# Sparse and dense attention layer: the items of a head laid out anew over its twenty units

## The chip, the cores and the metric

The kernel runs on one core of a Trainium2 chip. The metric is the device time of one execution in microseconds; the time before is the median of three runs.

## The reference

The layer takes x of shape (4, 2048, 256). First comes a full attention with 16 heads of 16 and a layer norm; then a routed branch (8 heads over 256 chosen tokens each) and a dense branch are added, and a second layer norm follows. The change is in the dense branch, which computes, for each of 4 batches and 8 heads of 64:

```
qkv = jnp.einsum('bth,hnd->bntd', X, wqkv)
Q, K, V = jnp.split(qkv, 3, axis=-1)
Q = _rope(Q, pos, N_ROT, BASE);  K = _rope(K, pos, N_ROT, BASE)
att = jnp.einsum('bnqd,bnkd->bnqk', Q, K) / jnp.sqrt(64)
att = jnp.where(causal, att, -jnp.inf)
AV = jnp.einsum('bnqk,bnkd->bnqd', jax.nn.softmax(att, axis=-1), V)
return AV.transpose(0, 2, 1, 3).reshape(b, t, NH_D * HP) @ wo
```

## The kernel before

The kernel has stages one after the other: projections and full attention (to about 4000 us), a norm, the choice of tokens, the routed branch, and from 4708 us on the dense branch, in which 32 heads are worked off, two to a pair, four pairs to a batch. Each engine walks the same list of steps in the same order (`run`, `pair_steps`), and does its own part of each step; semaphores join them. So the list is PE's order, and DVE's, ACT's, POOL's and SP's too, and an engine that waits at one step holds up all its later ones.

While a head's attention is computed, the next head is prepared. A head has 20 units (`NU`), one for each pair of key tiles of a quarter of 512 queries. For each unit the list has `scores` (PE: scores of 512 queries against two key tiles into one of two banks d_ps, L1577, L1578, on the diagonal also L1580; ACT: the exponential into one of four slots d_e, L1624; POOL: its addition into d_esum, L1501, L1508). In even units `values` of the two units before follow (PE, L1594). At a quarter's end come `half` and `join` (ACT and DVE take the values out, L1638, L1704) and `sum` (PE folds d_esum with ones, L1600; ACT copies it to d_rd, L1644). `inverse` is DVE's reciprocal of 128 columns of d_rd (L1711), four to a quarter, and `scale` is POOL's multiplication with it (L1520). Both are made for two heads together, so they stand in odd heads for quarters 0 to 2, and in the next pair's even head for quarter 3.

Between these stand the items of preparation (`preparation(e)`), which all go through a ring of two PSUM slots d_pm:
- `product` k (0 to 3): PE projects 512 tokens from d_xc (four matrix multiplications, L1547); DVE rotates them (L1667, L1668, which frees the slot, L1670, L1672). SP then loads the piece of d_xc after the next (L1415), as d_xc holds two.
- `split` k: ACT rounds to a high part (L1632), DVE takes the low part (L1681), and SP copies both to where PE reads them, with seven DMAs (L1451). Split k's cast waits until the copies of split k - 2 have landed. Two semaphores, one for even and one for odd k, tell of landings.
- `chunk` (40 a head): the scores of one tile of 128 queries against up to 512 keys, causal ones only (PE, L1557, L1558, on the diagonal L1560), of which DVE takes the row maximum (L1685). "c5/1" is tile 5 against keys 512 to 1023. The first chunk of tile 4k waits for split k's landing.
- `turn`: the maxima transposed (PE L1564, DVE L1697) and copied by two DMAs to d_lo (L1456), for which the next head's first scores wait.
- `out` (16 in even heads): the output projection of the pair before (PE, L1604) and DVE's addition to d_y (L1719). In three odd heads there are `stats` and `norm` of the batch before instead (L1725, L1738), which use no slot.

Of the kernel before, what the change touches and what calls it, by code (L numbers as in the profile page):

```python
# [16 lines left out]
TT = T // P  # L17
CH = 512
NCH = T // CH
# [1145 lines left out]
LASTU = [1, 5, 11, 19]  # L1165
ESLOTS = 4
PIECES = 4
# [5 lines left out]
def dense_branch(nc, d, out):  # L1173
# [4 lines left out]
    with ctx:  # L1178
# [71 lines left out]
        CHUNKS = [(t, c) for t in range(TT) for c in range(t // NCH + 1)]  # L1250
# [17 lines left out]
        def preparation(e):  # L1268

            todo = {u: [] for u in range(NU)}  # L1270
            for ch in range(NCH):
                todo[ch].append(("product", e, ch))
            for ch in range(NCH):
                todo[ch + 1].append(("split", e, ch))
            first, last = 4, 16
            for n in range(len(CHUNKS)):
                todo[first + n * (last - first + 1) // len(CHUNKS)].append(("chunk", e, n))
            todo[17].append(("turn", e, 0))
            return todo

        def pair_steps(first=False, outputs=True, norm=False, load=False, more=True):

            out = []
            for e in range(2):
                todo = preparation(e + 1) if e == 0 or more else {u: [] for u in range(NU)}
                if e == 0 and outputs:
                    for t in range(TT):
                        todo[6 + t * 11 // TT].append(("out", 0, t))
                if e == 1 and norm:
                    for t in range(TT):  # L1290
                        todo[t // 2].append(("stats", 0, t))
                        todo[t // 2 + 4].append(("norm", 0, t))
                if e == 1 and load:
                    todo[14].append(("y_in", 0, 0))
                if e == 0 or more:
                    out.append(("values_in", e + 1, 0))
                if more:
                    out.append(("weights_in", e + 2, 0))
                here = not (first and e == 0)
                for u in range(NU):  # L1300
                    out.append(("scores", e, u))
                    items = todo[u]
                    middle = (len(items) + 1) // 2 if u % 2 == 0 else len(items)
                    out += items[:middle]
                    if u == 0 and here:
                        out += [("values", e - 1, NU - 2), ("values", e - 1, NU - 1), ("half", e - 1, 3)]
                    elif u % 2 == 0 and u > 0:
                        out += [("values", e, u - 2), ("values", e, u - 1)]
                        if u - 1 in LASTU:
                            out.append(("half", e, LASTU.index(u - 1)))  # L1310
                    out += items[middle:]
                    if u == 1 and here:
                        out += [("join", e - 1, 3), ("sum", e - 1, 3)]
                    if u - 2 in LASTU:
                        out += [("join", e, LASTU.index(u - 2)), ("sum", e, LASTU.index(u - 2))]
                    if e == 0 and here:
                        if u in (2, 3):
                            out += [("inverse", -1, 3 * PIECES + 2 * (u - 2) + n) for n in range(2)]
                        if u == 4:
                            out.append(("scale", -1, 3))  # L1320
                    if e == 1:
                        for c in range(QUARTERS - 1):
                            if u - LASTU[c] in (3, 4):
                                out += [("inverse", 0, c * PIECES + 2 * (u - LASTU[c] - 3) + n) for n in range(2)]
                            if u - LASTU[c] == 5:
                                out.append(("scale", 0, c))
            return out

# [14 lines left out]
        def places(steps):  # L1343

            found, n = {}, 0
            for s in steps:
                if s[0] in SCOREK:
                    found[s] = n
                    n += 1
            return found  # L1350
        MIDDLE = pair_steps()
        PAIR_SCORES = count(MIDDLE, SCOREK)
        BEFORE = {(k, e - 2, u): n - PAIR_SCORES for (k, e, u), n in places(MIDDLE).items() if e == 1}

        def run(engine, step):
# [21 lines left out]
            def batch(b, n, first, last):  # L1377
                n = walk(pair_steps(first=first, outputs=not first, norm=not first, load=not first), dict(n, **head_of(b, 0)))
                for pr in range(1, PAIRS - 1):
                    n = walk(MIDDLE, dict(n, **head_of(b, pr)))  # L1380
                return walk(pair_steps(more=not last), dict(n, **head_of(b, PAIRS - 1)))
            n = dict(ring=0, scored=0, slot=0, bank=0)
            opening = [("values_in", 0, 0), ("weights_in", 0, 0), ("weights_in", 1, 0), ("y_in", -1, 0)]
            todo = preparation(0)
            for u in range(NU):
                opening += todo[u]
# [463 lines left out]
```

## Time and profile before

| | |
|---|---|
| time, median of 3 runs (lowest to highest) | 7539.5 us (7504.92 to 7575.89) |
| profiled execution | 7559.15 us, span 7557.3 us, mean granted clock 0.877 |
| PE busy | 6585.8 us, 87% of the span |
| DVE busy | 4980.8 us, 66% |
| ACT busy | 3235.6 us, 43% |
| POOL busy | 1856.1 us, 25% |

The profile is that of one execution. PE's busy time is that of matrix multiplications by their modelled ends, so the idle time before an instruction is what to read. The dense branch takes some 2850 us of the span; the rest isn't touched.

### The profile page before, as it was taken

To read this page: it belongs to the slowest core of one execution; us is meant where nothing else is said; L and a number is where in the kernel's file an instruction comes from. 1 tells how busy PE (TensorE), PEld (TensorE's weight loads), DVE (VectorE), ACT (ScalarE), POOL (GpSimd) and SP (SyncE) were. 2 spreads that over 40 slices of the span, in tenths; PEclk is the share of its full clock that TensorE was granted. 3 is DMA by queue.
4 is the path that set the end of the run, shared out by engine and by line. 5 is a ranking of instruction groups with operands and counts; after the bars stand their busy time and mean duration, and the time that the engine had idled before them with its cause. 6 is when DMAs were issued, how large, how long until landed. Compare 5 with 4: busy or idle time off the path is not lost. (4 is left out here: it accounts for less than half of the span.)

```text
span 7557.3 us, 103740 instructions
## 1 busy us (share of the span) xinstructions
PE 6585.8 (87%) x31272; PEld 3285.7 (43%) x31272; DVE 4980.8 (66%) x8970; ACT 3235.6 (43%) x3980; POOL 1856.1 (25%) x1290
## 2 busy tenths in 40 slices
PE   8699999999999999999998277788888888888888
PEld 4334444444444444444353155344444554544454
DVE  5487787777777778788625933566566556566665
ACT  2165566666666656666712033133322222332232
POOL 5300000000000000000011065355544444544455
PEclk9797898888888979899958677899999999999999
DMA  5311111111111111111024234422233223232221
GB/s 207 147 42 31 36 36 38 34 41 31 40 31 39 33 38 34 40 37 35 11 91 142 44 84 78 127 63 63 66 92 84 66 64 86 64 84 78 83 63 37
DMA packets 303481, 480.13 MB, mean 64 GB/s; under 512 B 99362, under 2 KB 177764, under 8 KB 284036
## 3 DMA queue, kind: packets, MB, share of 16 engines
q1 hardware_dynamic: 288516, 454.66, 20.6%
q0 software_dynamic: 14464, 18.97, 1.5%
q8 instruction: 293, 4.80, 0.3%
q14 instruction: 208, 1.70, 0.1%
HBM read 260.60 MB, written 109.08 MB: 49 GB/s over the span
## 5 line engine op out<-in xcount | busy, mean ns | idle before, releaser
L491 DVE TENSOR_REDUCE b_mx<-b_pm 128x1 f32<-128x512 f32 x4096 | 2554.2, 683 | 640.2 <-PE b_pm L423 639.2
L467 ACT ACTIVATE b_e<-b_ps 128x1024 f32<-128x1024 f32 x2048 | 1998.4, 1022 | 1303.7 <-PE b_ps L413 1285.7
L423 PE MATMUL b_pm<-b_k,b_q 48*128 48x512 f32 x4096 | 1658.0, 499 | 123.6 <-DMA b_v<-scratch_vs 59.8
L423 PEld LDWEIGHTS b_pm<-b_k,b_q 48*128 48x128 f32 x4096 | 763.8, 209 | 1587.3 <-DVE b_mx L491 1334.4
L413 PE MATMUL b_ps<-b_q,b_k 50*128 50x512 f32 x4096 | 1363.0, 471 | 33.0 <-issue 22.5
L441 PE MATMUL b_po<-b_e,b_v 128*32 128x512 f32 x8192 | 1257.7, 690 | 0.9 <-ACT b_e L467 0.6
L1624 ACT ACTIVATE d_e<-d_ps 128x1024 f32<-128x1024 f32 (+1 forms) x640 | 601.3, 940 | 1313.0 <-PE d_ps L1578 743.8
L1685 DVE TENSOR_REDUCE d_mx<-d_pm 128x1 f32<-128x512 f32 (+3 forms) x1280 | 742.4, 604 | 552.9 <-PE d_pm L1558 399.8
L1508 POOL TENSOR_TENSOR d_esum<-d_esum,d_e 128x1024 f32<-128x1024 f32 (+1 forms) x384 | 812.7, 2117 | 656.8 <-ACT d_e L1624 647.9
L597 POOL MEMSET c_ones<- 1x128 f32 x1 | 0.2, 194 | 3481.3 <-POOLq L235 3481.3
L1557 PE MATMUL d_pm<-d_ks,d_qq 128*128 128x512 f32 (+3 forms) x1280 | 556.1, 435 | 280.3 <-DVE d_mx L1685 275.8
L413 PEld LDWEIGHTS b_ps<-b_q,b_k 50*128 50x128 f32 x4096 | 693.9, 210 | 81.7 <-issue 32.5
L1577 PE MATMUL d_ps<-d_qq,d_ks 128*128 128x512 f32 (+1 forms) x1280 | 610.6, 477 | 3.6 <-DMA d_lo<-d_mt 3.4
L1594 PE MATMUL d_po<-d_e,d_v 128*64 128x512 f32 (+1 forms) x2560 | 577.7, 573 | 0.0
L1578 PE MATMUL d_ps<-d_lo,d_k 128*128 128x512 f32 (+1 forms) x1280 | 487.8, 381 | 0.0
L1558 PE MATMUL d_pm<-d_k,d_lo 128*128 128x512 f32 (+3 forms) x1280 | 483.8, 384 | 0.0
L1557 PEld LDWEIGHTS d_pm<-d_ks,d_qq 128*128 128x128 f32 x1280 | 261.0, 204 | 473.5 <-DVE d_mx L1685 388.3
L1501 POOL TENSOR_TENSOR d_esum<-d_e 128x1024 f32<-128x1024 f32 (+1 forms) x128 | 269.4, 2105 | 685.1 <-ACT d_e L1624 685.1
L1547 PE MATMUL d_pm<-d_xc,d_w 128*128 128x512 f32 x512 | 264.3, 642 | 100.3 <-DMA d_xc<-scratch_x1t 65.3
L1577 PEld LDWEIGHTS d_ps<-d_qq,d_ks 128*128 128x128 f32 x1280 | 256.2, 200 | 127.9 <-issue 65.0
L1667 DVE TENSOR_TENSOR d_f<-d_pm,d_cos 128x512 f32<-128x512 f32 x128 | 87.5, 684 | 316.7 <-PE d_pm L1547 316.3
L441 PEld LDWEIGHTS b_po<-b_e,b_v 128*32 128x32 f32 x8192 | 168.3, 113 | 280.7 <-issue 270.1
(171 smaller groups left out, 6680.5 us busy)
## 6 DMA issues: line engine op xcount, KB each, us to landing
d_xc<-scratch_x1t SPq DMA_DIRECT2D x128, 512.0 KB, 4.8
b_q<-scratch_qs SPq DMA_DIRECT2D x128, 256.0 KB
b_k<-scratch_ks SPq DMA_DIRECT2D x128, 256.0 KB
d_qq<-d_h SPq DMA_DIRECT2D x256, 128.0 KB
scratch_qs<-a_s SPq DMA_DIRECT2D x8, 2048.0 KB, 6.7
scratch_ks<-a_s SPq DMA_DIRECT2D x8, 2048.0 KB, 6.6
scratch_vs<-a_v SPq DMA_DIRECT2D x4, 4096.0 KB, 17.6
b_q<-scratch_qs SPq DMA_DIRECT2D x128, 128.0 KB
```

The costliest lines, as they stand in the source:

```text
L413: last = pe.matmul(PS[k % 2][:, c * CH:(c + 1) * CH], K[e % NB][rows, j * P:(j + 1) * P], Q[e % NB][rows, quarter * CH:(quarter + 1) * CH] ...
L423: pe.matmul(pm[:, :], Q[e % NB][rows, t * P:(t + 1) * P], K[e % NB][rows, c * CH:(c + 1) * CH], start=True, stop=True).then_inc(ring_ready, 1)
L441: last = pe.matmul(PO[g * VW:(g + 1) * VW, :], V[hv % NB][:, quad * 4 + g, :], E[:, (2 * k + g // 2) % PSLOTS, g % 2 * CH:(g % 2 + 1) * CH ...
L467: nc.scalar.activation(E[:, k % PSLOTS, :], PS[k % 2][:, :], ACT.Exp, scale=HD ** -0.5).then_inc(e_ready, 1)
L491: nc.vector.reduce_max(MX[:, t, c:c + 1], pm[:, :], AX.X).then_inc(ring_read, 1)
L1508: nc.gpsimd.tensor_tensor(ESUM[:, s0, :, x0:CH], ESUM[:, s0, :, x0:CH], E[:, k % ESLOTS, :, x0:CH], ALU.add).then_inc(esum_ready, 1)
L1557: pe.matmul(pm[:, 0:w], QQ[e % 2][:, tile], KS[e % 2][:, keys], start=True, stop=False)
L1577: pe.matmul(ps[:, odd, x0:CH], KS[e % 2][:, keys], QQ[e % 2][:, queries], start=True, stop=False)
L1578: last = pe.matmul(ps[:, odd, x0:CH], K1[e % 2][:, keys], LO[e % 2][:, queries], start=False, stop=not diag)
L1594: last = pe.matmul(PO[c % 2][odd * DD:(odd + 1) * DD, x0:CH], V[e % 2][:, 2 * m + odd, :], E[:, k % ESLOTS, odd, x0:CH], start=(m == 0), s ...
L1624: nc.scalar.activation(E[:, k % ESLOTS, :, x0:CH], PS[n["bank"]][:, :, x0:CH], ACT.Exp, scale=DD ** -0.5).then_inc(e_ready, 1)
L1685: nc.vector.reduce_max(MX[:, t, c:c + 1], pm[:, 0:w], AX.X).then_inc(ring_read, 1)
```

## The change

The places of items in the list change; no step is added or dropped. Products move from units 0, 1, 2, 3 to 0, 1, 3, 5, splits from 1, 2, 3, 4 to 1, 2, 4, 6. Chunks still fill units 4 to 16, but four in an even unit and two in an odd one (before about three in each), and in an even unit two stand between scores and values and two behind the values. Outs go from units 6 to 16 to units 7 to 19, mostly one a unit, ahead of the unit's chunks. Inverses are one a unit for four units instead of two a unit for two, and the scale follows one or two units later.

```
-            for ch in range(NCH):
-                todo[ch].append(("product", e, ch))
-            for ch in range(NCH):
-                todo[ch + 1].append(("split", e, ch))
-            first, last = 4, 16
+            for ch, u in enumerate((0, 1, 3, 5)):
+                todo[u].append(("product", e, ch))
+            for ch, u in enumerate((1, 2, 4, 6)):
+                todo[u].append(("split", e, ch))
+            pairs = [u for u in range(4, 17) for _ in range(2 - u % 2)]
             for n in range(len(CHUNKS)):
-                todo[first + n * (last - first + 1) // len(CHUNKS)].append(("chunk", e, n))
+                todo[pairs[n // 2]].append(("chunk", e, n))
...
                     for t in range(TT):
-                        todo[6 + t * 11 // TT].append(("out", 0, t))
+                        todo[(7, 8, 9, 10, 11, 12, 13, 14, 15, 16, 17, 17, 18, 18, 19, 19)[t]].append(("out", 0, t))
...
                     items = todo[u]
-                    middle = (len(items) + 1) // 2 if u % 2 == 0 else len(items)
+                    chunks = [s for s in items if s[0] == "chunk"]
+                    rest = [s for s in items if s[0] != "chunk"]
+                    items = rest[:1] + chunks[:2] + rest[1:2] + chunks[2:] + rest[2:]
+                    middle = len(items) if u % 2 else len(rest[:1] + chunks[:2])
                     out += items[:middle]
...
                     if e == 0 and here:
-                        if u in (2, 3):
-                            out += [("inverse", -1, 3 * PIECES + 2 * (u - 2) + n) for n in range(2)]
-                        if u == 4:
+                        if u in (2, 3, 4, 5):
+                            out.append(("inverse", -1, 3 * PIECES + u - 2))
+                        if u == 6:
                             out.append(("scale", -1, 3))
                     if e == 1:
                         for c in range(QUARTERS - 1):
-                            if u - LASTU[c] in (3, 4):
-                                out += [("inverse", 0, c * PIECES + 2 * (u - LASTU[c] - 3) + n) for n in range(2)]
-                            if u - LASTU[c] == 5:
+                            if u - LASTU[c] in (3, 4, 5, 6):
+                                out.append(("inverse", 0, c * PIECES + u - LASTU[c] - 3))
+                            if u - LASTU[c] == 7:
                                 out.append(("scale", 0, c))
```

## Rows read from the trace of the kernel before

**Rows 1.** The dense stage: window, length, busy time by engine, granted clock, DMA share, GB/s.

```profile
4790.00:7480.00 2690.00, 2338.32 (x9730) 1312.61 (x9728) 1643.81 (x2895) 799.02 (x995) 1319.36 (x726) 0.95 0.27 73
```

**Rows 2.** Groups of PE in that stage: busy, mean ns | idle before, what ended it.

```profile
L1557 PE MATMUL d_pm<-d_ks,d_qq 128*128 128x512 f32 x1248 | 539.1, 432 | 271.2 <-DVE d_mx L1685 268.6 <-DVE d_r L1668 1.3 <-DMA d_lo<-d_zero 1.3
L1547 PE MATMUL d_pm<-d_xc,d_w 128*128 128x512 f32 x496 | 251.6, 632 | 62.6 <-DMA d_xc<-scratch_x1t 62.6
L1564 PE MATMUL d_pm<-d_idf,d_np 128*128 128x128 f32 x32 | 10.1, 316 | 14.0 <-DVE d_np L1692 12.7
L1577 PE MATMUL d_ps<-d_qq,d_ks 128*128 128x512 f32 x1246 | 595.5, 478 | 3.4 <-DMA d_lo<-d_mt 3.4
```

**Rows 3.** Timeline of PE, even head: start, duration, instruction, idle before.

```profile
6003.00 1.88 PE L1547 MATMUL d_pm<-d_xc,d_w 128*128 128x512 f32 x4
...
6008.64 1.98 PE L1547 MATMUL d_pm<-d_xc,d_w 128*128 128x512 f32 x4 [1.97 <-DMA d_xc<-scratch_x1t]
6010.55 1.51 PE L1594 MATMUL d_po<-d_e,d_v 128*64 128x512 f32 x8
...
6013.03 1.88 PE L1547 MATMUL d_pm<-d_xc,d_w 128*128 128x512 f32 x4
...
6016.70 0.30 PE L1557 MATMUL d_pm<-d_ks,d_qq 128*128 128x128 f32 x1
...
6017.50 1.94 PE L1594 MATMUL d_po<-d_e,d_v 128*64 128x512 f32 x8
6023.83 0.69 PE L1557 MATMUL d_pm<-d_ks,d_qq 128*128 128x384 f32 x1 [4.39 <-DVE d_mx L1685]
...
6029.15 0.50 PE L1557 MATMUL d_pm<-d_ks,d_qq 128*128 128x512 f32 x1 [0.33 <-DVE d_mx L1685]
```

**Rows 4.** Timeline of DVE on product 1 of that head.

```profile
6004.92 0.69 DVE L1667 TENSOR_TENSOR d_f<-d_pm,d_cos 128x512 f32<-128x512 f32 x1 [1.17 <-PE d_pm L1547]
...
6005.53 0.74 DVE L1668 STREAM_SHUFFLE d_r<-d_pm 128x512 f32<-128x512 f32 x1
6006.31 1.52 DVE L1670 TENSOR_TENSOR d_r<-d_r,d_sin 128x512 f32<-128x512 f32 x1
```

**Rows 5.** Timeline of SP: first and last of split 0's seven DMAs, last of split 1's.

```profile
6009.19 1.17 SPq L1451 DMA_DIRECT2D d_qq<-d_h  x2
...
6012.95 0.65 SPq L1451 DMA_DIRECT2D d_lo<-d_zero  x1
...
6018.69 0.64 SPq L1451 DMA_DIRECT2D d_lo<-d_zero  x1
```

**Rows 6.** Timeline of ACT: the casts of splits 2 and 3.

```profile
6014.74 0.62 ACT L1632 CAST d_h<-d_f 128x512 fp32r<-128x512 f32 x1 [0.34 <-DMA d_lo<-d_zero]
...
6022.11 0.62 ACT L1632 CAST d_h<-d_f 128x512 fp32r<-128x512 f32 x1 [3.95 <-DMA d_lo<-d_zero]
```

**Rows 7.** Timeline of PE in the odd head after it: its four larger waits.

```profile
6096.98 3.64 PE L1547 MATMUL d_pm<-d_xc,d_w 128*128 128x512 f32 x4 [2.02 <-DMA d_xc<-scratch_x1t]
...
6111.95 0.44 PE L1557 MATMUL d_pm<-d_ks,d_qq 128*128 128x384 f32 x1 [2.54 <-DVE d_mx L1685]
...
6116.23 0.50 PE L1557 MATMUL d_pm<-d_ks,d_qq 128*128 128x512 f32 x1 [1.52 <-DVE d_mx L1685]
...
6131.95 0.50 PE L1557 MATMUL d_pm<-d_ks,d_qq 128*128 128x512 f32 x1 [1.45 <-DVE d_mx L1685]
```

**Rows 8.** Windows as in rows 1: behind the 4.39 us wait, and what follows.

```profile
6021.90:6028.70 6.80, 4.87 (x17) 3.59 (x17) 2.86 (x6) 1.21 (x2) 1.31 (x2) 0.50 1.01 258
6028.70:6096.90 68.20, 62.91 (x271) 36.41 (x270) 36.10 (x69) 20.16 (x24) 34.05 (x19) 1.00 0.09 26
```

**Rows 9.** Groups of DVE in the stage, columns as in rows 2.

```profile
L1685 DVE TENSOR_REDUCE d_mx<-d_pm 128x1 f32<-128x512 f32 x1248 | 724.2, 604 | 545.1 <-PE d_pm L1558 394.4 <-PE d_pm L1560 144.4
L1711 DVE RECIPROCAL d_rd<-d_rd 128x128 f32<-128x128 f32 x240 | 210.7, 919 | 0.8
L1719 DVE TENSOR_TENSOR d_y<-d_pm,d_y 128x256 f32<-128x256 f32 x240 | 100.8, 421 | 131.0 <-PE d_pm L1604 130.4
```

## The prediction

> **What bounds the kernel now.** I read the page first, then the stretches, then the instructions of one pair of heads. The dense stage proper, from the end of its opening to its last head, is 2690 us long, and the mean granted clock in it is 0.95 [rows 1]. PE is the busiest engine with 2338 us, so at most some 352 us (4.7% of the span) are idle PE time there; DVE with 1644 us and POOL with 1319 us are far from full. PE's idle time stands ahead of three lines [rows 2]: 271.2 us before the chunks (L1557), nearly all ended by DVE's row maxima, 62.6 us before the projections (L1547), all ended by the load of d_xc, and 14.0 us before the turn. 31 heads are prepared in this stretch: 11.2 us for each.
>
> Where these lie shows in one pair. In the head at 6000 us (even, it has the "out" items), PE waits 1.97 us for d_xc before product 2 and 4.39 us before chunk c2 of row tile 2 [rows 3]. DVE's row maxima didn't make that second wait: they stand in DVE's order behind split 3, whose cast on ACT waited 3.95 us for split 1's copies to land [rows 6]; these went through SP, which needs about 0.63 us for each of the seven DMAs of a split, from 6009.2 for split 0 and to 6019.3 for split 1 [rows 5]. The rest is the ring of two: a third chunk in a row waits for the first one's maximum, 0.33 us in the row shown; this head has nine such waits of 0.24 to 0.54 us, 3.3 us together. With 0.8 before the turn that is 10.5 us. In the odd head at 6089 us there are 2.02, 2.54 and 1.52 us, two of 1.45 and 1.33 behind a pair of reciprocals [rows 7], three small ones (0.9), 0.8 before the turn and 0.6 before the next scores: 11.1 us. A stall costs twice: during 6021.9 to 6028.7, behind the 4.39 us, the granted clock is 0.50, that is 1.2 GHz, while it is 1.00 (2.4 GHz) in the 68 us after it [rows 8].
>
> **The change, part by part.** The work is the same: no instruction is added or taken away, only places in the order.
>
> *Product 2 from unit 2 to 3, product 3 from 3 to 5.* Product 2's d_xc load arrives at 6008.6. In the new order the values 0/1 and scores 3 stand before it (1.44 and 1.04 us), and PE gets there at 6006.7 + 2.5 = 6009.2. The wait of 1.97 is gone. SP has the same DMAs; up to split 0 its order is unchanged, then split 1's seven stand before the load for the next head, which isn't needed for a head's length.
>
> *What is late next: chunk c0 of row tile 0.* It reads split 0's copies. PE reached it at 6016.70 [rows 3]; without the 1.97 wait and without product 3's 1.71 in front it gets there at 6013.0. The copies' chain is untouched: product 1 done at 6004.7, DVE on it and on split 0 from 6004.92 [rows 4], SP from 6009.19 to 6013.6 [rows 5], landed by 6014.74, when the cast that waits for them goes [rows 6]. So a new wait of 1.7 us; worked the same way 2.0 us in the odd head. Bounds: 0.5 us, if DVE's 1.52 us multiplication takes 0.69 as its others do, and 4 us, if split 0 lands as late as split 1 did (2.8 us after its last issue instead of 1.1).
>
> *Split 2 in unit 4, split 3 in unit 6.* Split 3's cast now comes about 12 us after split 1's DMAs went out and doesn't wait: the 4.39 (odd head: 2.54 and part of 1.52) is gone. Split 2's cast takes the place, but waits only until 6014.7, DVE's subtraction ends at 6016.1, the maxima of c0 and c1 at 6016.8, and PE's values 2/3 (1.87 us [rows 3]) last until 6017.2: hidden. Split 1 lands 4.5 us after split 0 by SP's pace, at 6019.3 to 6022.1; PE reaches chunk tile 4 behind product 3 at about 6020.9: 0 to 1.2, I take 0.
>
> *Product 3 in front of c4/0 and c4/1.* c4/1 needs product 3's slot: read after multiplication and shuffle, 1.6 us behind PE's end (DVE 6004.92 to 6006.27 for a product done at 6004.72 [rows 4]); c4/0 covers 0.47, so a wait of 1.2. Then c5/0 needs c4/0's maximum, behind the whole product (3.0: 0.2 to start and four operations of some 0.7) and 0.69: PE has done c4/0, the wait, a short c4/1 and scores 6 by 2.85, so 0.9; then DVE has an inverse (0.92 [rows 9]) and split 3 before c5/0, so 0.25 before c6. Together 2.35 us, all new. Bounds 1 and 4.5.
> The multiplication by d_sin takes 1.52 us in the row shown, where the one by d_cos takes 0.69 [rows 4]. The Trainium skill (GPSIMD Engine Reference, Specifications) says that GpSimd and VectorE share their path to the SBUF and contend when the VectorE instruction has two SBUF inputs; product 3's last two operations are such. By that rule up to 1.6 us come on top in each head, as POOL adds up in unit 5 what ACT has just written, and the sum would be some 50 us smaller.
>
> *Chunks in pairs.* An even unit now has two, the values (1.87), two; an odd one two. Between scores (0.95) and chunk pairs (0.94) PE takes 4.7 us for six chunks from values to values, DVE at most 6 x 0.69 = 4.1 (mean of all widths 0.60 [rows 9]): no third chunk waits. In even heads an "out" goes before the pair, three ring items in a row again, but the last waits for the out's short addition (0.42 [rows 9]): about 0.23 in each of ten units, 2.3 us against 3.3. In odd heads one inverse a unit (0.92) fits beside two or four chunks; I take 0.8 us for all against 3.7 now (0.9 + 1.45 + 1.33). This part alone is worth 1.0 and 2.9 us.
>
> *Turn and the end of a head.* c15/2 and c15/3 both stand behind the values as the last did: 0.8 stays. In odd heads an inverse comes between the maximum and the copy of d_mt, up to 0.6 later; the next scores wait for its copy now and then (3.4 us in all [rows 2], of them 0.6 in the odd head shown). I take 0.8 for odd heads, as good as unchanged. In even heads four outs move there: slack grows.
>
> *Reciprocals and scales* shift by one to two units; the outs that read them stand 20 units on. Nothing. *Opening:* chunks of tile 0 come before product 3, with nothing else to do: 0 to 6 us, I take 3.
>
> **Sum.** Even head: 1.7 + 2.35 + 2.3 + 0.8 = 7.2 against 10.5. Odd: 2.0 + 2.35 + 0.8 + 0.8 + 0.8 = 6.8 against 11.1. The mean of 3.8 us for 31 heads: -118 us. Clock: 0.95 over 2690 us is some 260 us at half speed, which costs about 110 us of work. The 1.7 to 2 us stall at c0 is as long as the one for d_xc and will bring as many low stretches as that did; those behind the 4.39 and 2.5 us go. I take half: -50. Opening +3. In all -165 us: 7559 (the profiled execution's time) becomes 7394. The median of the runs is 20 us under the profiled one, so 7375.
>
> **The rivals.**
> *B, the clock gives nothing back.* The idle time falls by 118, but low stretches stay as frequent, as the remaining waits of 1 to 2 us in units 4 to 6 suffice. 7559 - 115 - 20 = 7424. For it: in the odd head the clock fell right behind the wait of 2.02; against it: the 68 us with nine waits of under 0.6 had a clock of 1.00 [rows 8].
> The Trainium skill (TensorE: Matmul & The Clock Gate, A second HAM failure mode: psum-queue depth-cycling) says that frequent micro-idles between groups of matmuls make the clock swing; the 1.00 of the long stretch speaks against it for waits of this size; by it B would be the likeliest.
> *C, the stall only moves.* SP's fourteen DMAs for splits 0 and 1 set the pace from product 1 to tile 4, and PE waits at c0 and c4 for what it waited for elsewhere; with stretched DVE operations 9.5 us a head remain. 31 x 1.7 = 53: 7559 - 53 - 20 = 7486. For it: SP's pace [rows 5]; against it: the paired reciprocals and third chunks go in any case.
> *D, slower.* Split copies land 3 us later than reckoned (split 1's did lag by 2.8 us behind its last issue). Then PE waits 4.5 at c0 and 3 at c4/0, at the head of its queue with values and scores behind, plus 2.35 and the rest 4: 14 us against 11.2, and both stalls bring low stretches (2.2 us more than now). 31 x 5 = 155: 7559 + 155 - 20 = 7694. It decides from about 1.5 us later landing on. Against it: split 0 landed 1.1 us after its issue.
> *E, much better.* c0 hardly waits and the clock stays up: idle under 5 us a head, 31 x 6.2 = 190, and 80 from the clock: 7559 - 270 - 20 = 7269. For it: PE has 13% of the stage idle and no engine is full; against it: c0 has its cover taken away.
> That the order doesn't change on the engines isn't possible: each walks the same list.
>
> **How the numbers follow.** Forecast -165 (-130 to -200): 0.44; B 0.16; C 0.18; D 0.08; E 0.14. A measurement of this kernel tells 1%, 75 us, from no change: the forecast, B and E are faster, C within: 0.73 faster, with a share of C within 1% 0.19, slower 0.08. The range leaves out D and the far half of E, and takes in C and the spread of the runs: 7300 to 7495.
>
> **What would show it.** In the trace after: no wait for d_xc before product 2; a new one of 1.5 to 2.5 us before c0 of tile 0, ended by the copies' landing; one of 1.2 and one of 0.9 around c4/1 and c5/0; no waits behind pairs of reciprocals; the L1557 idle time at 150 to 190 us instead of 271; a clock of 0.97 or more in the stage. Wrong it is if waits of 4 us appear at c0 or c4/0, or if the clock stays at 0.95.

## The result, and the profile after

| | before | changed |
|---|---|---|
| median of the runs on one chip (lowest to highest) | 7555.75 us (7504.92 to 7575.89, 4 runs) | 7272.68 us (7239.65 to 7320.76, 4 runs) |
| profiled execution, span | 7557.3 us | 7303.3 us |
| the dense stage, first to last turn | 2670.9 us | 2424.1 us |
| idle PE time in it | 348 us | 165 us |
| time in it at a granted clock of 0.5 | 249 us | 89 us |

The changed kernel takes 0.9635 of the time before (95% interval 0.9592 to 0.9678). The forecast was 7375 with a range from 7300 to 7495; the median of 7273 lies below it. The direction and most of the mechanism hold, the size doesn't. The ratios here and below leave out an execution that is over 1.5% above the fastest one of its kernel; of the profiled executions these are e1's and e11's. Of the 254 us between the two profiled spans 247 lie in the stage from the transposition of the first head's maxima to that of the last, 7 outside it. (The medians are 283 us apart: the changed kernel's profiled execution is 32 us above its median.)

The transpositions of the turns, all of them: count, then first and last start; first the kernel before, then the changed one.

```profile
L1564 PE MATMUL d_pm<-d_idf,d_np x32: 299/316/330, 4797.0 to 7467.9; 128*128 128x128 f32 x32
```

```profile
L1567 PE MATMUL d_pm<-d_idf,d_np x32: 300/316/331, 4788.4 to 7212.5; 128*128 128x128 f32 x32
```

The changed kernel's lines are 3 higher. The stage as a window, with the columns of [rows 1], and PE groups of it (from 4790 to 7220 us), with those of [rows 2]:

```profile
4788.40:7212.50 2424.10, 2259.03 (x9646) 1247.36 (x9646) 1669.53 (x2876) 791.29 (x988) 1308.11 (x719) 0.98 0.31 81
```

```profile
L1560 PE MATMUL d_pm<-d_ks,d_qq 128*128 128x128 f32 (+1 forms) x1240 | 557.3, 450 | 142.1 <-DMA d_lo<-d_zero 58.0 <-DVE d_mx L1688 43.0 <-DVE d_r L1671 32.4
L1550 PE MATMUL d_pm<-d_xc,d_w 128*128 128x512 f32 x496 | 234.4, 595 | 1.0 <-DVE d_mx L1688 1.0
L1567 PE MATMUL d_pm<-d_idf,d_np 128*128 128x128 f32 x31 | 9.8, 316 | 18.0 <-DVE d_np L1695 18.0
L1580 PE MATMUL d_ps<-d_qq,d_ks 128*128 128x512 f32 x1242 | 574.2, 463 | 4.0 <-DMA d_lo<-d_mt 3.5 <-ACT d_e L1627 0.5
```

The 62.6 us that the projections waited for d_xc [rows 2] are gone; the 1.0 left was ended by a row maximum. The chunks' 271.2 us are 142.1, and what ends them is another: the landing of the copies (58.0), the row maxima (43.0 instead of 268.6) and product 3's slot (32.4).

The even head that answers to [rows 3], on PE's timeline (start, duration, instruction, idle before):

```profile
6043.67 1.88 PE L1550 MATMUL d_pm<-d_xc,d_w 128*128 128x512 f32 x4
...
6049.39 0.33 PE L1560 MATMUL d_pm<-d_ks,d_qq 128*128 128x128 f32 x1 [1.79 <-DMA d_lo<-d_zero]
...
6055.56 1.88 PE L1550 MATMUL d_pm<-d_xc,d_w 128*128 128x512 f32 x4
6056.88 0.80 PE L1560 MATMUL d_pm<-d_ks,d_qq 128*128 128x512 f32 x1
...
6058.89 0.33 PE L1560 MATMUL d_pm<-d_ks,d_qq 128*128 128x128 f32 x1 [0.97 <-DVE d_r L1671]
...
6061.06 0.73 PE L1560 MATMUL d_pm<-d_ks,d_qq 128*128 128x512 f32 x1 [0.68 <-DVE d_mx L1688]
```

Product 2 (6043.67) and product 3 (6055.56) wait for nothing. The three waits are those of the forecast: c0 for split 0's landing, c4/1 for product 3's slot, c5/0 for the maxima behind its rotation. Behind these no wait over 0.15 us follows up to the 0.53 before this head's turn, where the head of [rows 3] had nine from 0.24 to 0.54.

SP's pace is unchanged [rows 5], some 0.65 us for a copy: the last DMA of splits 0 and 1, and on ACT the cast of split 2, which shows split 0's landing, and that of split 3, which doesn't wait any more [rows 6].

```profile
6047.57 0.66 SPq L1454 DMA_DIRECT2D d_lo<-d_zero  x1
...
6052.09 0.63 SPq L1454 DMA_DIRECT2D d_lo<-d_zero  x1
```

```profile
6049.37 0.62 ACT L1635 CAST d_h<-d_f 128x512 fp32r<-128x512 f32 x1 [0.56 <-DMA d_lo<-d_zero]
...
6061.49 0.61 ACT L1635 CAST d_h<-d_f 128x512 fp32r<-128x512 f32 x1
```

Windows behind the waits of 0.97 and 0.68 us and up to the next low stretch, with the columns of [rows 1]: as in [rows 8], 1.2 GHz for a few us, then 2.4 GHz for a head's length.

```profile
6061.20:6064.60 3.40, 3.40 (x11) 1.77 (x13) 2.49 (x5) 0.90 (x2) 1.71 (x1) 0.50 0.21 55
6064.70:6146.40 81.70, 74.99 (x320) 41.29 (x316) 53.88 (x109) 24.17 (x30) 41.90 (x23) 1.00 0.27 72
```

### The profile page after: what moved, and what is told of

It is laid out like the page before. It is cut to its first block and busy times, and to the rows that moved or that the text cites. A ratio compares the mean times of both kernels' runs of the same rounds, so it can differ in the third digit from the quotient of the medians.

```text
span 7303.3 us, 103748 instructions
## 1 busy us (share of the span) xinstructions
PE 6518.1 (89%) x31272; PEld 3233.2 (44%) x31272; DVE 5018.0 (69%) x8970; ACT 3233.6 (44%) x3980; POOL 1854.8 (25%) x1290
## 5 line engine op out<-in xcount | busy, mean ns | idle before, releaser
L423 PE MATMUL b_pm<-b_k,b_q 48*128 48x512 f32 x4096 | 1637.3, 492 | 127.8 <-DMA b_v<-scratch_vs 60.1
L413 PE MATMUL b_ps<-b_q,b_k 50*128 50x512 f32 x4096 | 1342.9, 465 | 39.0 <-issue 29.2
L441 PE MATMUL b_po<-b_e,b_v 128*32 128x512 f32 x8192 | 1240.1, 681 | 0.9 <-ACT b_e L467 0.6
L1560 PE MATMUL d_pm<-d_ks,d_qq 128*128 128x512 f32 (+3 forms) x1280 | 576.3, 451 | 153.3 <-DMA d_lo<-d_zero 62.8
L1580 PE MATMUL d_ps<-d_qq,d_ks 128*128 128x512 f32 (+1 forms) x1280 | 591.1, 462 | 4.3 <-DMA d_lo<-d_mt 3.5
L1597 PEld LDWEIGHTS d_po<-d_e,d_v 128*64 128x64 f32 x2560 | 159.2, 139 | 288.7 <-issue 224.3
L1550 PE MATMUL d_pm<-d_xc,d_w 128*128 128x512 f32 x512 | 245.1, 602 | 39.1 <-DMA d_w<-in_wd 34.8
```

The source lines that it names most:

```text
L413: last = pe.matmul(PS[k % 2][:, c * CH:(c + 1) * CH], K[e % NB][rows, j * P:(j + 1) * P], Q[e % NB][rows, quarter * CH:(quarter + 1) * CH] ...
L423: pe.matmul(pm[:, :], Q[e % NB][rows, t * P:(t + 1) * P], K[e % NB][rows, c * CH:(c + 1) * CH], start=True, stop=True).then_inc(ring_ready, 1)
L441: last = pe.matmul(PO[g * VW:(g + 1) * VW, :], V[hv % NB][:, quad * 4 + g, :], E[:, (2 * k + g // 2) % PSLOTS, g % 2 * CH:(g % 2 + 1) * CH ...
L1560: pe.matmul(pm[:, 0:w], QQ[e % 2][:, tile], KS[e % 2][:, keys], start=True, stop=False)
L1580: pe.matmul(ps[:, odd, x0:CH], KS[e % 2][:, keys], QQ[e % 2][:, queries], start=True, stop=False)
L1597: last = pe.matmul(PO[c % 2][odd * DD:(odd + 1) * DD, x0:CH], V[e % 2][:, 2 * m + odd, :], E[:, k % ESLOTS, odd, x0:CH], start=(m == 0), s ...
```

## The experiments

The runs' times wander by 1% or more, and in the profiled ones the granted clock of the stages ahead of the dense one accounts for it: over the seventeen executions the time at a granted clock of 0.5 ahead of the dense stage ran from 1379 us (e10) to 1840 us (e11), and the stage's start moved with it, from 4725 to 4886 us (0.36 us for each us, with a correlation of 0.99). So beside the ratio each experiment is read by its dense stage, from the first turn to the last, split in three: idle PE time; clock, half of the busy time at a granted clock of 0.5; and the rest, the work. The three are sums over the trace's records.

| kernel | ratio to before (95%) | stage | idle | clock | work |
|---|---|---|---|---|---|
| before | 1 | 2671 | 348 | 106 | 2216 |
| changed | 0.9635 (0.9592 to 0.9678) | 2424 | 165 | 42 | 2217 |
| e14 changed again | 0.9654 (0.9598 to 0.9710) | 2419 | 173 | 28 | 2219 |
| e1 products and splits alone | 0.9964 (0.9922 to 1.0006) | 2664 | 331 | 100 | 2232 |
| e2 chunk pairs alone | 0.9781 (0.9685 to 0.9877) | 2578 | 251 | 99 | 2228 |
| e3 reciprocals alone | 0.9892 (0.9815 to 0.9970) | 2631 | 323 | 90 | 2219 |
| e4 outs alone | 0.9996 (0.9957 to 1.0035) | 2639 | 338 | 100 | 2201 |
| e5 all but products and splits | 0.9783 (0.9748 to 0.9819) | 2516 | 242 | 77 | 2197 |
| e6 all but chunk pairs | 0.9826 (0.9761 to 0.9891) | 2570 | 252 | 106 | 2213 |
| e7 all but reciprocals | 0.9787 (0.9762 to 0.9812) | 2491 | 208 | 60 | 2223 |
| e10 all but outs | 0.9724 (0.9658 to 0.9790) | 2466 | 177 | 51 | 2238 |
| e8 values first in unit 4 | 0.9548 (0.9518 to 0.9579) | 2379 | 125 | 36 | 2219 |
| e9 and product 3 behind chunks | 0.9621 (0.9580 to 0.9662) | 2410 | 143 | 43 | 2224 |
| e11 e8, product 3 before the values | 0.9600 (0.9549 to 0.9651) | 2404 | 149 | 26 | 2228 |
| e12 e11 and norms apart | 0.9674 (0.9619 to 0.9729) | 2416 | 162 | 25 | 2229 |
| e13 changed, half the addition | 0.9630 (0.9578 to 0.9683) | 2411 | 157 | 50 | 2204 |
| e15 e8, norms apart, d_y later | 0.9614 (0.9553 to 0.9675) | 2378 | 132 | 26 | 2220 |

The two executions of the changed kernel say how well the columns repeat: idle within 8 us, clock within 15, work within 3, stage within 5. They are only two.

### One part alone

e1 has the first lines of the change and nothing else:

```
+  for ch, u in enumerate((0, 1, 3, 5)):
+      todo[u].append(("product", e, ch))
+  for ch, u in enumerate((1, 2, 4, 6)):
+      todo[u].append(("split", e, ch))
```

> The kernel before with products in units 0, 1, 3, 5 and splits in 1, 2, 4, 6 only. Theory T (each part takes away the waits that stand in the trace of before at its place, and the parts add up): the d_xc waits (2.0 us a head) and the 4.4 and 2.5 us behind split 3 go, waits of 1.8, 1.0 and 0.7 us as in the changed kernel come, so about 2 us of idle PE time a head less (60 us) and 40 us from the clock: 0.987, 100 us faster. Idle before L1547 under 5 us. Rival R (the ring's third chunks set PE's pace, the stalls only move): at most 30 us faster, 0.996 or above.

Theory T is wrong here by its size: 7 us of the stage, and a ratio that could be none. e1's PE groups and its timeline in an even head, first on PE, then on DVE:

```profile
L1557 PE MATMUL d_pm<-d_ks,d_qq 128*128 128x128 f32 (+1 forms) x1239 | 537.6, 434 | 313.1 <-DVE d_mx L1685 226.2 <-DMA d_lo<-d_zero 56.6 <-DVE d_r L1668 30.1
L1547 PE MATMUL d_pm<-d_xc,d_w 128*128 128x512 f32 x496 | 242.3, 612 | 0.9 <-DMA d_xc<-scratch_x1t 0.9
```

```profile
6024.68 0.33 PE L1557 MATMUL d_pm<-d_ks,d_qq 128*128 128x128 f32 x1 [1.78 <-DMA d_lo<-d_zero]
6030.48 0.44 PE L1557 MATMUL d_pm<-d_ks,d_qq 128*128 128x384 f32 x1 [1.81 <-DVE d_mx L1685]
6035.69 0.33 PE L1557 MATMUL d_pm<-d_ks,d_qq 128*128 128x128 f32 x1 [0.97 <-DVE d_r L1668]
6037.87 0.50 PE L1557 MATMUL d_pm<-d_ks,d_qq 128*128 128x512 f32 x1 [1.68 <-DVE d_mx L1685]
```

```profile
6027.81 1.75 DVE L1711 RECIPROCAL d_rd<-d_rd 128x128 f32<-128x128 f32 x2
6029.48 0.62 DVE L1681 TENSOR_TENSOR d_l<-d_f,d_h 128x512 fp32r<-128x512 f32 x1
6030.14 0.62 DVE L1685 TENSOR_REDUCE d_mx<-d_pm 128x1 f32<-128x128 f32 x2
```

The d_xc wait is gone, but c2 waits 1.81 us since DVE has two reciprocals in unit 3 ahead of split 2's subtraction and the maxima, and the third chunk of unit 5 (c5/0) waits 1.68 us, as it follows c4/1 directly, with no scores between. The first goes with the reciprocals one a unit: it isn't there in e6, which has them so, and is 1.25 us in e7, which has them in pairs. The second shrinks with two chunks in an odd unit: 1.66 us in e6, 0.69 in e7.

e2 has the chunks' places and the order within a unit alone:

```
+  pairs = [u for u in range(4, 17) for _ in range(2 - u % 2)]
+  todo[pairs[n // 2]].append(("chunk", e, n))
+  items = rest[:1] + chunks[:2] + rest[1:2] + chunks[2:] + rest[2:]
```

> The kernel before with the chunks' places (four in even units, two in odd) and the order scores, two chunks, values, two chunks only. Theory T: third-chunk waits go (3.3 us in even heads, 0.9 in odd), the d_xc waits and those behind split 3 stay: about 2 us a head, 65 us, nothing from the clock: 0.991. Rival R (the pairs carry nearly the whole gain): 150 us or more faster, 0.980 or below.

93 us of the stage, nearly all idle time (348 to 251). T gave 65, R 150 or more: T's kind, half as much again. e3 has the reciprocals one a unit alone (the change's last two hunks).

> The kernel before with one reciprocal a unit instead of two only. Theory T: the waits of 1.3 to 1.5 us behind pairs of reciprocals in odd heads shrink, four of them (1.52, 1.45, 1.33 and part of 2.54), but the third-chunk waits stay: 2 to 2.5 us in each of 16 odd heads, 35 us and 5 from the clock: 0.995. Rival: they only spread into four smaller waits of the same sum, 1.000.

40 us, as expected, but split otherwise: 25 us of idle time and 17 of clock, where 35 and 5 were expected. e4 has the outs' places alone (the change's line with the sixteen units).

> The kernel before with the outs one a unit from unit 7 to 19 only, in the old order within a unit. Theory T: an out in every unit behind three chunks adds small waits in some and takes them in others, four outs leave the chunk units: 0 to 15 us faster, 0.998 to 1.000. Rival (the outs crowd the ring): 40 us or more faster, as four of 56 ring items leave the crowded units of even heads.

The ratio shows nothing; its interval just reaches 32 us. The profiled stage is 32 us shorter, between the theory's 0 to 15 and the rival's 40, but only 10 us of it are idle time, 15 are in the work column.

### One part taken out

e5 is the changed kernel with products in units 0 to 3 and splits in 1 to 4.

> The changed kernel with products back in units 0 to 3 and splits in 1 to 4. Alone, the products' move brought 0.4% and 7 us of the stage, where the changed kernel has 75 us more than the sum of its parts alone. Theory I (the products' move pays only together with the chunk pairs, since product 3's rotation then has scores between it and the next chunk's maximum): the 2.0 us for d_xc and 2.5 to 4.4 us at chunk c2 return, the waits at c0, c4/1 and c5/0 go, about 3 us a head with the clock: 80 to 95 us slower than the changed kernel, 0.975 of before. Rival (the move is worth nothing in either surrounding, the rest is clock and chance): 0.965.

Theory I holds: 92 us of the stage, though alone the same move brought 7. The waits are back where they stood before:

```profile
L1560 PE MATMUL d_pm<-d_ks,d_qq 128*128 128x128 f32 (+1 forms) x1234 | 547.9, 444 | 158.5 <-DVE d_mx L1688 148.2 <-DMA d_lo<-d_zero 1.1 <-DVE d_r L1671 0.9
L1550 PE MATMUL d_pm<-d_xc,d_w 128*128 128x512 f32 x483 | 233.6, 607 | 61.8 <-DMA d_xc<-scratch_x1t 61.8
```

e6 has the chunks back in the old places and order.

> The changed kernel with the chunks back at about three a unit in the old order within a unit. Theory I (the parts help each other: with three chunks in a row the third stands behind product 3's rotation or a reciprocal, whatever their place): 93 us that the pairs bring alone and 60 more, 150 us slower than the changed kernel, 0.983 of before. Rival (the parts add up): 93 us slower, 0.976.

146 us, against 93 alone: as theory I expected. e7 has the reciprocals back in pairs.

> The changed kernel with the reciprocals back in pairs. Theory T (a pair of reciprocals holds the ring for 1.8 us, and pairs of chunks leave only 0.3 to 0.8 us of slack outside the values): two waits of about 1 us in units 5, 8 and 9 of odd heads: 30 us slower than the changed kernel, 0.968 of before. Rival (the values between the chunk pairs, 1.9 us, cover a pair of reciprocals): 0 to 5 us, 0.964.

67 us, against 40 alone; theory and rival were both too low. Here the pair in unit 3 stands in front of the maxima of unit 4 again, the case that e1 shows, and the even heads are 3 us longer too (median 82.0 instead of 78.9 us from turn to turn). e10 has the outs back in units 6 to 16.

> The changed kernel with the outs back in units 6 to 16, one or two a unit. Theory: an out costs PE no wait as long as it stands alone ahead of a pair of chunks; where two stand in a unit the second goes between chunks and values, and DVE's addition of 0.42 us is hidden too: 0 to 15 us slower than the changed kernel, 0.964 to 0.966 of before. Rival (the four outs moved past the chunks carry part of the gain, 0.2 us each and more crowded units): 40 us, 0.969.

41 us of the stage: the rival's figure, not the theory's. And again idle time shows only 12 of them; 21 are in the work column.

### Waits that the idle time doesn't show

An out goes ahead of two chunks; the second of these needs the out's slot. e13 takes nothing but half of DVE's addition away:

```
-  nc.vector.tensor_tensor(Y[:, k, :], pm[:, 0:C], Y[:, k, :], ALU.add).then_inc(ring_read, 1)
+  nc.vector.tensor_tensor(Y[:, k, 0:P], pm[:, 0:P], Y[:, k, 0:P], ALU.add).then_inc(ring_read, 1)
```

> The changed kernel with DVE's addition of an out over 128 of 256 columns (half of the dense branch's sum is left out); PE's work is the same. Theory W (behind an out the second chunk waits for the addition, 0.2 us that the next matrix multiplication's weight load spends and PE's idle time doesn't show): the addition takes about 0.13 us less, 240 times: 15 to 30 us less in the stage, about 0.003 under the changed kernel, while PE's idle time hardly falls; the weight loads' wait for d_y (L1560 for L1722, 72 us) falls below 45. Rival (a wait that PE's idle time doesn't show costs nothing): no difference in the stage, under 8 us.

> The changed kernel itself again. Both: 0.9635 of before within its interval, the stage within 10 us of 2424.

The stage is 8 to 13 us shorter, short of W's 15 and at the edge of the rival's 8, as this execution had 8 to 22 us more of clock loss. Idle time and work together fall from 2382 (2391 in the repetition) to 2361 us, 20 to 30 us; the whole runs don't tell them apart (7271.64 us against 7276.43 on the same chip). Heads that ran wholly at the full clock leave the clock out: from turn to turn an even head took 78.75 us (median of 9) in the changed kernel, 78.78 (10) in its repetition and 77.40 (7) in e13. That is 1.4 us a head or 20 us for fifteen, and only 0.3 of the 1.4 is idle time. The waits of PE's weight loads for that addition show the rest (total, number, longest), first in the changed kernel's repetition, then in e13:

```profile
PEld d_pm L1560 <- DVE d_y L1722: 73.5, 150, 0.6
PE d_pm L1560 <- DVE d_y L1722: 0.5, 3, 0.2
```

```profile
PEld d_pm L1560 <- DVE d_y L1722: 53.4, 150, 0.5
```

150 waits of half a microsecond for the out's slot, and PE's own idle time has 0.5 us of them: the multiplication before is still counted as busy. They cost PE time all the same: e13's weight loads wait 20 us less, and the even heads are shorter by as much. Such waits stand in the work column. W's 45 was a little low (53.4), and the idle time fell more than it had it, but the kind is right.

In e10, where two outs share many units, this row has 225 waits and 105 us. In heads that ran at the full clock in both kernels an even head of e10 is 4.7 us longer than one of the changed kernel (8 heads), an odd one 2.6 shorter (5 heads, without the stage's first odd one, where no out stands behind the turn): 2.1 us a pair, of which 0.7 are idle time. The other 1.4 make 21 us in fifteen pairs, e10's surplus in the work column.

### Beyond the changed kernel

e8 lays unit 4 out as scores, values, c0 to c3, split 2.

```
                     middle = len(items) if u % 2 else len(rest[:1] + chunks[:2])
+                    if u == 4:
+                        items, middle = chunks + rest, 0
```

> The changed kernel with unit 4 laid out as scores, values, four chunks, split 2 last. Theory C (the 1.8 us before c0 are the landing of split 0's copies, 58 us in the stage, which the values can cover): the wait falls to under 0.5 us, 45 us of idle time and 10 to 20 us by the clock: 0.956 of before. Rival (four chunks in a row wait for maxima what c0 saved): 1.4 us come back at c2, 0.963.

Theory C holds for the idle time: 45 us of the stage, 40 of them idle. Of its 10 to 20 us of clock the column shows 7 against the changed kernel's first execution and none against its second. e8's chunk group, and the place in its timeline where c0 stood waiting:

```profile
L1562 PE MATMUL d_pm<-d_ks,d_qq 128*128 128x128 f32 (+1 forms) x1240 | 550.2, 444 | 102.5 <-DVE d_mx L1690 55.1 <-DVE d_r L1673 27.7 <-DMA d_lo<-d_zero 10.2
```

```profile
6056.59 1.94 PE L1599 MATMUL d_po<-d_e,d_v 128*64 128x512 f32 x8
6058.66 0.33 PE L1562 MATMUL d_pm<-d_ks,d_qq 128*128 128x128 f32 x1
...
6060.19 0.44 PE L1562 MATMUL d_pm<-d_ks,d_qq 128*128 128x384 f32 x1 [0.66 <-DVE d_mx L1690]
```

The values cover the landing; c2 then waits 0.66 us as a third chunk in a row. At 0.9548 this beats both kernels; its interval (0.9518 to 0.9579) ends just below those of the changed kernel's two sets of runs, which begin at 0.9592 and 0.9598.

e9 also puts product 3 behind the chunks of unit 5, split 3 behind those of unit 6, and moves the reciprocal out of unit 5.

```
+  if u in (5, 6):
+      items, middle = chunks + rest, 2 if u == 6 else len(items)
...
-  if u in (2, 3, 4, 5):                 # even heads' reciprocals
+  if u in (2, 3, 4, 6):
...
+  at = ((4, 6, 7, 8), (9, 10, 11, 12), (14, 15, 16, 17))[c]      # odd heads'
```

> As the one with the values first in unit 4, and product 3 behind the chunks of unit 5, split 3 behind those of unit 6, no reciprocal in unit 5. Theory P (the waits of 1.0 and 0.7 us at c4/1 and c5/0 are for product 3's slot and its rotation ahead of maxima in DVE's order): both go, at most 0.2 stays: 1.4 us a head, 43 us, another 5 by the clock: 0.949 of before, 7165 to 7190 us. Rival (the rotation of 3 us and split 3 then stand before the maxima of unit 6 and PE waits at c6 instead): 0.956.

e11 instead puts product 3 in unit 6 right before the values and split 3 at the end of unit 7; unit 6 then has three chunks.

```
-  for ch, u in enumerate((0, 1, 3, 5)):   # products
+  for ch, u in enumerate((0, 1, 3, 6)):
-  for ch, u in enumerate((1, 2, 4, 6)):   # splits
+  for ch, u in enumerate((1, 2, 4, 7)):
...
+  units = [u for u, m in zip(range(4, 17), (4, 2, 3, 2, 4, 2, 4, 2, 4, 2, 4, 3, 4)) for _ in range(m)]
...
+  if u == 6:
+      items, middle = chunks[:1] + rest[:1] + chunks[1:] + rest[1:], 2
+  if u == 7:
+      items, middle = chunks + rest, 2
```

> As the one with the values first in unit 4, and product 3 in unit 6 right before the values, split 3 at the end of unit 7, chunks 4, 2, 3, 2, 4, ... 3, 4 a unit. Theory P (the waits of 1.0 and 0.7 us around product 3 are its slot, 1.6 us, and its rotation, 3.0 us, and the values, 1.9 us, with the scores behind them cover both): 1.3 us a head less than with the values first alone, 40 us and 5 by the clock: 0.949 of before. Rival (as when product 3 stood behind the chunks of unit 5, the wait goes to the maxima after it): 0.955 or more.

Theory P fails in both: 2410 and 2404 us where e8 has 2379. Nor does the wait mainly go to the maxima of the next unit, as the rival had it. The groups of e9, then of e11:

```profile
L1565 PE MATMUL d_pm<-d_ks,d_qq 128*128 128x128 f32 (+1 forms) x1240 | 539.5, 435 | 99.1 <-DMA d_lo<-d_zero 40.9 <-DVE d_mx L1693 37.7 <-DVE d_y L1727 10.4
L1555 PE MATMUL d_pm<-d_xc,d_w 128*128 128x512 f32 x484 | 250.6, 643 | 21.9 <-DVE d_mx L1693 20.2 <-DMA d_xc<-scratch_x1t 1.6
```

```profile
L1566 PE MATMUL d_pm<-d_ks,d_qq 128*128 128x512 f32 (+1 forms) x1246 | 550.5, 442 | 126.5 <-DVE d_mx L1694 58.8 <-DMA d_lo<-d_zero 42.2 <-DVE d_y L1728 20.1
```

The waits for product 3's slot (d_r) are no longer among those named, but those for the copies' landing are up from 10.2 to some 41 us: without 1.7 us of product 3 ahead of it, c4/0 comes before split 1 has landed. In e9 product 3 moreover is third in a row and waits for a maximum (20.2 us); in e11 the outs' additions show as 20.1 us of PE's idle time. It is the landing of SP's fourteen copies that now sets when PE can go on with c4/0.

e12 adds to e11 other places for the norms of three odd heads, e15 adds them to e8, with the load of d_y in the next pair. The remarks behind # are not in the code.

```
-  todo[t // 2 + 4].append(("norm", 0, t))
+  todo[9 + t if t < 8 else (17, 17, 17, 17, 18, 18, 18, 18)[t - 8]].append(("norm", 0, t))
-  todo[14].append(("y_in", 0, 0))      # e == 1 of the batch's first pair
+  todo[19].append(("y_in", 0, 0))      # e12: there too
+  todo[4].append(("y_in", 0, 0))       # e15: e == 0 of the second pair
```

> The kernel with product 3 before the values, and in the three odd heads with the norm of the batch before, the norms one a unit in units 9 to 16 and four in 17 and 18 each, the load of d_y in unit 19. Theory: these heads take 88 us instead of 74 since DVE has 16 stats and 16 norms (about 15 us) in units 0 to 11 beside the maxima; 3 to 8 us less in each of three: 15 us, 0.002 under the kernel without it. Rival (DVE's sum over the head is what counts): no difference.

> The kernel with the values first in unit 4, the norms of a batch one a unit from 9 to 16 and four in 17 and 18 each, and the load of d_y in unit 4 of the next pair's even head. Theory Y (in the kernel with the norms apart SP waited in unit 19 for the last output's landing and held up the next head's d_xc, 27 us in three heads): the norm heads stay at 79 us and d_xc waits go: 25 us under the kernel with the values first, 0.951 of before. Rival (the load of d_y itself, 2 MB beside the copies of the splits, delays their landing in whatever place): no gain.

The norm heads fall to 79 us from turn to turn in both, from 86 in e11 (3 to 8 us were expected) and from 88 in e8. But e12's stage is 12 us longer than e11's, where 15 less were expected: the waits for d_xc are back with 27.2 us. SP waits in unit 19 for the last output's landing (2.6 us at most, 7.5 in all three heads) before it issues the load of d_y, and the load of d_xc behind it.

In e15 the d_xc waits are 4.8 us, but the chunks wait 12.1 us for the outs' additions (d_y), and the stage is e8's to 1 us (2378):

```profile
L1562 PE MATMUL d_pm<-d_ks,d_qq 128*128 128x384 f32 (+1 forms) x1243 | 548.1, 441 | 100.4 <-DVE d_mx L1690 42.4 <-DVE d_r L1673 28.0 <-DVE d_y L1724 12.1
L1552 PE MATMUL d_pm<-d_xc,d_w 128*128 128x512 f32 x496 | 243.5, 615 | 4.8 <-DMA d_xc<-scratch_x1t 4.8
```

Theory Y isn't borne out in the time: 0.9614, above e8. The 27 us of the three norm heads come back in the even head right behind each of them: these take 88.4, 89.0 and 87.1 us, where e8 has 79.2, 79.2 and 77.2. In the first of them the scores wait 1.83 us, product 2 waits 1.54 for d_xc, and the first out's addition, with a chunk behind it, waits for the load of d_y, which was issued at 5618.82 (DVE, then PE):

```profile
5627.09 0.42 DVE L1724 TENSOR_TENSOR d_y<-d_pm,d_y 128x256 f32<-128x256 f32 x1 [3.83 <-DMA d_y<-scratch_y]
5627.57 0.50 PE L1562 MATMUL d_pm<-d_ks,d_qq 128*128 128x512 f32 x1 [3.21 <-DVE d_y L1724]
```

## Why the prediction was wrong in size and right in kind

Here are the terms of the forecast's sum, us of idle PE time a head, beside means over the 15 even heads and the 12 odd ones without norms, sorted by where the waits stand:

| | even, forecast | even, measured | odd, forecast | odd, measured |
|---|---|---|---|---|
| before | 10.5 | 9.7 | 11.1 | 10.8 |
| c0, for split 0's landing | 1.7 | 1.8 | 2.0 | 1.8 |
| c4/1 and c5/0, around product 3 | 2.35 | 1.6 | 2.35 | 1.6 |
| other chunks | 2.3 | 0.6 | 0.8 | 0.2 |
| turn and next scores | 0.8 | 0.6 | 1.6 | 0.6 |
| changed | 7.2 | 4.7 | 6.8 | 4.2 |

- **Products 2 and 3 later.** Right: the d_xc wait is gone (62.6 us to none).
- **c0 late next.** Right: 1.79 us in the even head where 1.7 was worked out; 58.0 us over 31 heads, 1.9 each.
- **Split 3's cast.** Right, it doesn't wait. Split 2's landing wait is hidden behind the values, as forecast.
- **Product 3 ahead of c4/1 and c5/0.** Right in kind: 0.97 and 0.68 us, where 1.2 and 0.9 were worked out, and nothing at c6 (0.25). It was 0.7 us a head too high. The Trainium skill's rule on the shared path (GPSIMD Engine Reference, Specifications) would have added up to 1.6 us here; product 3's multiplication by d_sin took 0.77 us on average over 31 heads (at most 0.82) instead of 0.69. Elsewhere in the stage the trace agrees with the rule. Before the change, the 60 of these 124 multiplications that had no two-input GpSimd operation beside them took 0.69 us each; the 48 that had one for over a fifth of their time took 1.26 on average and up to 1.54.
- **Chunks in pairs: the step that failed.** The prediction put it as "about 0.23 in each of ten units, 2.3 us against 3.3" for even heads and 0.8 for odd ones, "worth 1.0 and 2.9 us". Measured, PE's idle time behind unit 6 is 0.5 us in even heads, in gaps too short to be named, and nil in odd ones; the 0.2 there stands at c2. The waits behind the outs do exist, as e13 shows, but at PE's weight loads, behind the end of the multiplication before. The forecast set them in full against a base that counts only what shows as idle time. The kernel before has hidden waits too: its weight loads of chunks wait 373.7 us for maxima where PE idles 268.6; in the changed kernel it is 125.5 for maxima and 72.4 for the outs' additions against 43.0. The work column has both, and is 2216 and 2217 us. This term makes 33 us of idle time over the 27 heads.
- **Turn and next scores.** 15 us less than forecast: the 0.8 us for the next scores of each odd head wasn't there.
- **The base of even heads.** The 0.8 us "before the turn" stands in odd heads alone; even ones had 9.7 us, not 10.5. With odd heads' 10.8 this takes 17 us off what could be gained.
- **Norm heads.** They were counted like other odd heads; they had 21.2 us idle and lost 9.2 of it, not 4.3: 15 us more.
- **Clock.** Forecast -50 us; 106 fell to 42 in the profiled execution and to 28 in the repetition. Right in kind, 14 us low at least. Its half was taken, not worked out, so that it came this close is partly luck.
- **Opening.** Forecast +3; all outside the stage is 7 us shorter: 10 us, within the spread of such stretches.

Idle time fell by 183 us where 118 were forecast. The 65 between them are the chunks' 33, product 3's 19, turn and scores 15 and the norm heads' 15, less the base's 17 and 1 for the stage's first head, with 1 of rounding. With the clock's 14 and the opening's 10 that is 89 us, the gap between the forecast's 165 and the 254 of the two spans. In the medians another 13 us come on top, as the changed kernel's profiled execution is 32 us above its median and not 20.

The signs that the prediction named came out as it had them, but for the chunks' idle time, 142 us where 150 to 190 were named; the stage's clock is 0.98.

The parts do not add up. Alone they bring 7, 93, 40 and 32 us, 172 together, and the whole brings 247; taken out they cost 92, 146, 67 and 41. The forecast walked one head of the whole new order from start to end, which has the interaction in it; e1's expectation, made part by part, was 100 us where 7 came.

Rival B (the clock gives nothing) is refuted by the clock column, C and D by the waits' sizes. E named the size, an idle time near 5 us a head (5.3 measured) and 80 us of clock (64), and was given 0.14; its ground, "c0 hardly waits", was not what happened. The range left out the far half of E and gave the chunk term no bound towards no idle time at all.
The Trainium skill's rule on micro-idles (TensorE: Matmul & The Clock Gate, A second HAM failure mode: psum-queue depth-cycling) finds both here. The clock is 1.00 over the 68 us with nine waits under 0.6 us [rows 8]; but in the changed kernel 7 of the 21 low stretches begin right behind the pair of 0.97 and some 0.6 us at c4/1 and c5/0, as the window from 6061.20 does.

What stays open: where the 15 us in e4's work column come from. Its weight loads wait 32 us less for maxima than those of the kernel before (338.6 against 371.0), which would fit, but no run isolates it.

## What to carry to other kernels

Where several engines walk one list of steps, walk one round of the new order through from start to end, with each queue's position: a move that is worth next to nothing alone (7 us) can be worth 92 beside the others, since the next wait in line is the one that another part takes away. With a ring of two, put long work that needs no slot between pairs of ring items, and ahead of the first item that waits for copies; when a stall is removed, ask which queue's landing the engine now reaches too early. Take the base of such a sum from the mean of many rounds, and in the same measure as its terms. And read the weight loads' waits beside the matrix engine's idle time, as a wait shorter than the multiplication before it shows only there.

## What the runs showed of the hardware

- The stage's length is idle time + clock + nearly a constant: in seventeen profiled executions of fifteen orders the remainder is 2197 to 2238 us.
- Long waits of PE were mostly followed by stretches at 1.2 GHz, short ones seldom. Before the change such a stretch began during the wait or up to 4 us behind it for 31 of 36 waits over 2.5 us, for 13 of 34 from 1.7 to 2.5 us, and for none of 205 under 0.6. In the changed kernel it was 7 of 7, 5 of 24 and 2 of 33, and besides 16 of 86 waits from 0.6 to 1.7 us; there 0.97 us and some 0.6 follow each other, so that one stretch counts for both. The time at 1.2 GHz fell from 249 to 89 us as the idle time fell from 348 to 165.
- A wait of a weight load that ends before the multiplication ahead of it does isn't idle time of PE and still costs: 150 of some 0.5 us at 0.5 us of idle time, and 20 us of them taken away made fifteen even heads 1.4 us shorter each.
- VectorE's 128x512 multiplication of two SBUF tiles took 0.69 us alone and up to 1.54 with a two-input GpSimd operation beside it (before the change); its multiplication of a PSUM tile by d_cos took 0.63 to 0.69 with or without one.
- Ahead of the dense stage, where no kernel differs, the time at the low clock was 1379 to 1840 us from one execution to the next, and the stage began from 4725 to 4886 us. Such a spread can hide 32 us as e4's in whole runs.
